# Down projection with stationary activations and natural output rows, in an eight-core FFN and convolution kernel

## The chip, the cores and the metric

The kernel runs on the 8 cores of one Trainium2 chip. Every core has TensorE (PE, matmuls, into the accumulators in PSUM), VectorE (DVE), ScalarE (ACT), GpSimd (POOL) and SyncE (SP, which here only issues DMAs). The engines run their own instruction lists in order and wait for each other through semaphores. The metric is the device time in microseconds of the slowest core. Each core takes 16 of the 64 batches (BATCH_SPLIT 4) and 16 of the 32 channels (CHAN_SPLIT 2), so it has 256 rows (batch, channel) of 512 numbers, and no core talks to another.

## What is computed

```python
x = x + L0_ffn(L0_cond(x, cond_weights, itok_0))        # (64, 32, 512)
#   L0_cond: einsum('bct,bcd->bdt', x, W[condition])    mixes the 32 channels
#   L0_ffn:  (silu(x @ gate_w.T) * (x @ up_w.T)) @ down_w.T,  512 -> 1792 -> 512
#            gate_w, up_w, down_w = ternary integers * a scale per output row
x = x + L1_ffn(L1_cond(x, ..., itok_1))
#   L1_cond: causal convolution along t with a kernel per channel from a
#            state-space model (N = 64), + u * D, masked by a length per batch
#   L1_ffn:  fp8-quantized input @ fp8-quantized w.T (512 x 512), quantized output
```

## The kernel before, in words

**Rows and tiles.** The 256 rows of a core are two tiles of 128 rows: tile tt holds 8 of the 16 channels (HT) for all 16 batches. T = 512 is KT = 4 chunks of 128, FF = 1792 is NJ = 14 chunks j of 128.

**First FFN.** The mix matmuls leave y transposed (t on the partitions, rows in the free dimension), split into a high and a low fp32r part by ACT and DVE. For each j PE computes gate(j) and up(j), each 8 matmuls with a 128 x 128 weight block stationary and 256 rows moving (L942). ACT makes silu(j) (L454), DVE multiplies it with up, hidden(j) (L582); ACT copies it to h_hi (L460) and POOL subtracts to get h_lo (L354; for the last j DVE does, L808). Two iterations later (DOWN_LAG) PE does down_proj(j), L959: for four chunks c and two parts, 8 matmuls of 256 columns, with a block of the down weights stationary and h moving, accumulating in the two banks acc. The result is transposed: output index on the partitions.

**Work beside the loop.** DVE also computes the state-space tables (j = 0 to 5), the convolution kernel's parts (j = 7) and the quantization of w1 (j = 9 to 12), in an order written out in side_work; PE's conv_kernel (L979) stands in iteration 7. ACT scales w1 in iterations 7 and 8 (L486). Weights come by DMAs that POOL issues (768 KB per j), the convolution kernel goes to DRAM from SP's queue and returns as Toeplitz blocks, toep, 8 DMAs of 512 KB (L339), in which partition p reads from an address p elements further on.

**The tail.** For tile 0 DVE scales and adds the residual (L859), for tile 1 ACT scales (L514) and POOL adds (L437). ACT makes magnitudes (L510), PE sums them over the partitions by matmuls with ones, behind warm-up matmuls (L986, L994), DVE turns the row sums into powers of two (L864, L865) and scales x1 to z (L871). ACT and DVE split z into two fp16 parts u (L519, L878), reordering them by channel. convolve(tt), L1008, has 96 small matmuls per tile: one per channel, lag block d and part pair, with a Toeplitz block stationary and 16 to 64 columns of u moving. DVE multiplies by the unscale factors (L826) and quantizes (L819, L816, L822), ACT too (L540); last_product (L1023) multiplies by w1 with 48 matmuls of 128 columns per tile, again behind warm-ups; then the output's quantization (L544, L819 to L822), a join by matmuls (L1033), rows_out (L832), and the store (L342, L560).

## Time and profile before

| | us |
|---|---|
| median of 3 runs (lowest, highest) | 91.69 (91.64, 91.82) |
| the profiled execution | 90.93 |
| its span on the slowest core (6) | 89.1 |
| spans of the eight cores | 86.9 to 89.1 |
| PE busy on core 6 | 75.8 (85%) |
| DVE busy | 63.6 (71%) |
| ACT, POOL busy | 31.5, 32.3 |
| DMA | 18.82 MB, 211 GB/s mean |

The span runs from the first to the last instruction of a core; the execution's own time is 1.83 us longer. The busy share of PE is an average over the loop, where it works without a pause, and the tail, where it waits. Names: x is x1, w_raw, w_exp and w_q are w1_raw, w1_exp and w1_q, and x_in is also the buffer in which act_h and z lie. PE stands for matmuls, PEld for the loading of the stationary operand. PEclk is the granted TensorE clock, 1.00 for 2.4 GHz and 0.50 for 1.2 GHz.

### The profile page before, as it was taken

The numbers are of one execution on the slowest core, as the hardware profiler recorded it, in microseconds if no ns is written. First come the engines' busy times: TensorE is split into PE (matmuls) and PEld (weight loads), VectorE is DVE, ScalarE is ACT, GpSimd is POOL, SyncE is SP. The second block draws the span as 40 slices with busy tenths as digits, with TensorE's granted clock in tenths as the row PEclk, the third lists the DMA queues.
The fourth block names the chain that finished last, engine by engine and source line by source line (L and its number), as shares of the span: only waits on it lengthen the run. The fifth ranks groups of instructions, "written<-read, shape, count | busy, mean of one in ns | idle before, by whom it ended". The sixth has DMA issues, their size and how long they took to land.

```text
span 89.1 us, 2170 instructions; the slowest of 8 cores (86.9 to 89.1 us)
## 1 busy us (share of the span) xinstructions
PE 75.8 (85%) x853; PEld 72.4 (81%) x853; DVE 63.6 (71%) x177; ACT 31.5 (35%) x70; POOL 32.3 (36%) x62
## 2 busy tenths in 40 slices
PE   5991999999799998999999999897049979999820
PEld 5971999989699997999999999786039969999610
DVE  0598733889999999472399999558997697633670
ACT  0600053313034460495624123155928312326500
POOL 4299200184679545332054054918306000000000
PEclk9999569999999999999999999999855699999997
DMA  1979999999999999999980898999997100000024
GB/s 19 201 181 337 336 293 307 328 360 329 367 336 338 332 309 347 352 325 336 309 246 9 243 145 85 215 279 336 161 172 225 42 0 0 11 0 0 0 81 155
DMA packets 8986, 18.82 MB, mean 211 GB/s; under 512 B 1552, under 2 KB 6160, under 8 KB 8848
## 3 DMA queue, kind: packets, MB, share of 16 engines
q0 software_dynamic: 2160, 11.01, 38.9%
q1 hardware_dynamic: 6096, 6.71, 32.8%
q10 hardware_dynamic: 720, 0.97, 3.6%
q8 instruction: 6, 0.10, 0.6%
q14 instruction: 4, 0.03, 0.1%
HBM read 18.12 MB, written 0.57 MB: 210 GB/s over the span
## 4 chain that ended last, share of the span: by engine, by line
PE 48%; DVE 31%; DMA 8%; issue 5%; ACT 3%; SPq 1%; DVEq 0%; ACTq 0%
PE ps_gate L942 8%; PE acc L959 8%; DMA x_in<-x_mix 8%; PE ps_up L942 7%; PE ps_misc L1008 4%; PE ps_up L1008 4%; DVE x_in L582 4%; PE ps_gate L1023 3%; PE acc L1023 3%; PE acc L933 3%; DVE u L878 3%; DVE x_in L871 3%; PE ps_misc L933 2%; PE ps_misc L979 2%; PE acc L986 2%
## 5 line engine op out<-in xcount | busy, mean ns | idle before, releaser
L354 POOL TENSOR_TENSOR h_lo<-x_in,h_hi 128x256 fp32r<-128x256 f32 x13 | 11.7, 903 | 19.0 <-ACT h_hi L460 19.0
L959 PE MATMUL acc<-h_hi,ffn_weights 128*128 128x256 f32 x56 | 14.4, 290 | 0.6 <-DVE h_lo L808 0.4
L959 PE MATMUL acc<-h_lo,ffn_weights 128*128 128x256 f32 x56 | 14.0, 282 | 0.0
L460 ACT ACTIVATE h_hi<-x_in 128x256 fp32r<-128x256 f32 x14 | 5.8, 417 | 22.0 <-DVE x_in L582 22.0
L959 PEld LDWEIGHTS acc<-h_hi,ffn_weights 128*128 128x128 f32 x56 | 10.7, 191 | 1.2 <-issue 0.9
L582 DVE SCALAR_TENSOR_TENSOR x_in<-ps_up,param,x_in 128x256 f32<-128x256 f32 x14 | 6.7, 481 | 5.6 <-PE ps_up L942 3.0
L959 PEld LDWEIGHTS acc<-h_lo,ffn_weights 128*128 128x128 f32 x56 | 10.7, 191 | 0.0
L942 PE MATMUL ps_gate<-y_hi,ffn_weights 128*128 128x256 f32 x56 | 9.6, 290 | 0.0
L942 PE MATMUL ps_up<-y_hi,ffn_weights 128*128 128x256 f32 x56 | 9.0, 283 | 0.0
L942 PE MATMUL ps_gate<-y_lo,ffn_weights 128*128 128x256 f32 x56 | 9.0, 283 | 0.0
L942 PE MATMUL ps_up<-y_lo,ffn_weights 128*128 128x256 f32 x56 | 9.0, 283 | 0.0
L942 PEld LDWEIGHTS ps_gate<-y_hi,ffn_weights 128*128 128x128 f32 x56 | 7.8, 191 | 0.3 <-ACT y_hi L496 0.2
L986 PE MATMUL ps_gate<-ones 128*128 128x128 bf16 x81 | 6.9, 262 | 1.0 <-POOL ones L406 1.0
L942 PEld LDWEIGHTS ps_up<-y_lo,ffn_weights 128*128 128x128 f32 x56 | 7.7, 192 | 0.0
L942 PEld LDWEIGHTS ps_up<-y_hi,ffn_weights 128*128 128x128 f32 x56 | 7.7, 192 | 0.0
L942 PEld LDWEIGHTS ps_gate<-y_lo,ffn_weights 128*128 128x128 f32 x56 | 7.7, 192 | 0.0
L454 ACT ACTIVATE x_in<-ps_gate,param 128x256 f32<-128x256 f32 x14 | 6.5, 462 | 3.1 <-PE ps_gate L942 3.0
L350 POOL DMA_DIRECT2D ffn_weights<-weights x13 | 7.2, 574 | 0.0
L986 PEld LDWEIGHTS ps_gate<-ones 128*128 128x128 bf16 x81 | 6.4, 121 | 1.0 <-POOL ones L406 1.0
L1008 PEld LDWEIGHTS ps_up<-u,toep 128*128 128x128 f16 x96 | 5.7, 132 | 1.0 <-issue 1.0
L1008 PE MATMUL ps_up<-u,toep 128*128 128x64 f16 (+3 forms) x96 | 5.7, 250 | 0.8 <-issue 0.8
L519 ACT ACTIVATE u<-x_in 128x256 f16<-128x256 f32 x4 | 5.4, 1349 | 2.7 <-DVE x_in L871 2.5
(166 smaller groups left out, 143.4 us busy)
## 6 DMA issues: line engine op xcount, KB each, us to landing
ffn_weights<-weights POOLq DMA_DIRECT2D x13, 768.0 KB, 14.0
toep<-conv_kernel_padded SPq DMA_DIRECT2D x8, 512.0 KB, 12.3
w_raw<-w SPq DMA_DIRECT2D x1, 1024.0 KB, 11.1
x_in<-x_mix SPq DMA_DIRECT2D x2, 256.0 KB, 5.0
x_in<-x_mix ACTq DMA_DIRECT2D x2, 256.0 KB, 7.2
ffn_weights<-weights POOLq DMA_DIRECT2D x1, 512.0 KB, 6.8
x_residual<-x_rows SPq DMA_DIRECT2D x1, 512.0 KB, 8.8
ffn_weights<-weights POOLq DMA_DIRECT2D x1, 256.0 KB, 9.4
```

What stands on the lines that cost most here:

```text
L350: pool.dma_start(w_all[:, j, :, :], weights[j, :, :, :]).then_inc(s_w[j], 16)
L354: nc.gpsimd.tensor_tensor(h_lo[:, j % HBUFS, :], act_h[:, j % HBUFS, :], h_hi[:, j % HBUFS, :].bitcast(F32), ALU.subtract).then_inc(s_hlo, 1)
L454: A(act_h[:, j % HBUFS, :], pg[j % 2][:, 0:ROWS], ACT.Silu, scale=gate_sc[:, j:j + 1]).then_inc(s_silu, 1)
L460: A(h_hi[:, j % HBUFS, :], act_h[:, j % HBUFS, :], ACT.Copy).then_inc(s_hhi, 1)
L519: A(u_chunks(0, tt, n), scaled_chunks(tt, n), ACT.Copy).then_inc(s_u0, 1)
L582: V.scalar_tensor_tensor(act_h[:, j % HBUFS, :], pu[j % 2][:, 0:ROWS], up_sc[:, j:j + 1], act_h[:, j % HBUFS, :], ALU.mult, ALU.mult).then ...
L933: last = M(mix_banks[k][:, g * P:(g + 1) * P], x_in[:, g, k * P:(k + 1) * P], mix_w[:, g, :], start=True, stop=True)
L942: last = M(ps[:, 0:ROWS], w[:, j, k, :], (y_hi, y_lo)[part][:, k, :], start=(part == 0 and k == 0), stop=(part == 1 and k == KT - 1))
L959: last = M(acc_chunk(c), down_w[:, j, c * P:(c + 1) * P], h[:, j % HBUFS, :], start=(j == 0 and part == 0 and first), stop=(j == NJ - 1 an ...
L986: M(ps[:, 0:P], ones[:, :], ones[:, :], start=True, stop=True)
L1008: last = M(ps[:, hn, d * B:KT * B], toep[:, kp, h, T - (d + 1) * P:T - d * P], u[:, part, h, 0:KT - d, :].rearrange("p c b -> p (c b)"), s ...
L1023: last = M(last_banks[tt][n][:, co * P % (T // 2):co * P % (T // 2) + P], w1_q[:, c, co * P:(co + 1) * P], q[:, c, tile_cols(tt)], start=( ...
```

## The change

1. **Down projection.** h is stationary (128 rows of one tile) and the down weights move, 512 columns at a time: down_proj(tt, j) has 2 matmuls instead of 4 + 4, and acc[tt] holds tile tt with rows on the partitions. h_hi and h_lo of every j stay, in the place of the gate weights already used.
2. **Tile 1 deferred.** In the loop only tile 0 is projected. Behind it come down(0,12), tile 1 for j = 0 to 4 (DOWN_BETWEEN), down(0,13), and tile 1 for j = 5 to 13.
3. **Row sums.** A row's magnitude sum is now along the free dimension: ACT's Abs with accum_out, and three one-column steps of DVE. The column scale down_s comes as a row, broadcast to all partitions by a DMA (down_row), and multiplying by it and adding the residual are two DVE instructions per half, for both tiles.
4. **Transposes for u.** z is transposed by PE in fp32, 4 blocks per tile (turn), and ACT and DVE read u's parts from PSUM. The powers of two are spread over the columns by one matmul (spread_row_powers), and copied by ACT for POOL.
5. **Layouts.** The convolution kernel in DRAM has four channels next to each other (kpad, toep: [.., T, HS]); a Toeplitz block is read by PE with a step of 4 elements, each DMA piece is 4 KB instead of 1 KB, and the convolution's output in PSUM has runs of 16 batches where its columns lay 4 apart.
6. **Last product.** q is stationary and w1 moves, 24 matmuls of 256 columns per tile; output rows are natural, so the store and the residual load (now from x_mix, one DMA per tile) need no reordering.
7. **Warm-ups.** Those before the row sums and the last product go (WARM_SUM, WARM_LAST); 12 matmuls stand before each convolution.

```diff
+        h_hi, h_lo = (w_all[:, :, 0, n * ROWS:(n + 1) * ROWS] for n in range(2))
-        toep = sb("toep", [P, PARTS, H, T], F16)
+        toep = sb("toep", [P, PARTS, NHS, T, HS], F16)
...
-        WARM_START, WARM_SUM, WARM_LAST = 37, (20, 24), (20, 8)
+        WARM_START, WARM_CONV = 37, 12
+        DOWN_BETWEEN = 5
...
-            sp.dma_start(xr[:, :, :], x_rows).then_inc(s_xr, 16)
+            for tt in range(TILES):
+                own = bass.AP(tensor=x_mix.tensor, offset=tt * HT * T, ap=[[T, HT], [CH * T, B], [1, T]])
+                sp.dma_start(xr[:, tt, :], own).then_inc(s_xr[tt], 16)
             sp.dma_start(eye_f[:, :], eye).then_inc(s_eyel, 16)
+            sp.dma_start(down_row[:, :], bass.AP(tensor=down_s.tensor, offset=0, ap=[[0, P], [1, T]])).then_inc(s_ds, 16)
...
-                    src = bass.AP(tensor=kpad, offset=(r * H + hs * HS) * KPAD, ap=[[1, P], [KPAD, HS], [1, T]])
-                    sp.dma_start(toep[:, r, hs * HS:(hs + 1) * HS, :], src).then_inc(s_toep[hs], 16)
+                    src = bass.AP(tensor=kpad, offset=(r * NHS + hs) * KPAD * HS, ap=[[HS, P], [1, T * HS]])
+                    sp.dma_start(toep[:, r, hs, :, :].rearrange("p t i -> p (t i)"), src).then_inc(s_toep[hs], 16)
...
             def magnitudes(tt, n):
-                A(abs_x[:, tt, half_cols(n)], x1[:, tt, half_cols(n)], ACT.Abs).then_inc(s_abs, 1)
+                act.wait_ge(s_x1, 2 * tt + n + 1)
+                A(abs_x[:, half_cols(n)], x1[:, tt, half_cols(n)], ACT.Abs, accum_out=abs_sum[:, tt, n:n + 1]).then_inc(s_abs, 1)
             def first_part(tt, n):
-                act.wait_ge(s_us, 2 * tt + n + 1)
-                A(u_chunks(0, tt, n), scaled_chunks(tt, n), ACT.Copy).then_inc(s_u0, 1)
+                act.wait_ge(s_turn, 2 * tt + n + 1)
+                A(u_chunks(0, tt, n), turned(tt, n), ACT.Copy).then_inc(s_u0, 1)
...
+            def residual_sums(tt):
+                dve.wait_ge(s_acc, tt + 1)
+                for n in range(2):
+                    step(V.tensor_tensor(x1[:, tt, half_cols(n)], acc[tt][:, half_cols(n)], down_row[:, half_cols(n)], ALU.mult))
+                    dve.wait_ge(s_xr[tt], 16)
+                    V.tensor_tensor(x1[:, tt, half_cols(n)], x1[:, tt, half_cols(n)], xr[:, tt, half_cols(n)], ALU.add
+                                    ).then_inc(s_x1, 1)
...
-                for c in range(KT):
...
+                for part, h in enumerate((h_hi, h_lo)):
+                    last = M(acc[tt][:, :], h[:, j, tile_cols(tt)], down_w[:, j, :], start=(j == 0 and part == 0),
+                             stop=(j == NJ - 1 and part == 1))
...
-                                last = M(ps[:, hn, d * B:KT * B], toep[:, kp, h, T - (d + 1) * P:T - d * P],
-                                         u[:, part, h, 0:KT - d, :].rearrange("p c b -> p (c b)"),
+                                last = M(ps[:, hn, d:KT, :], toep[:, kp, hs, T - (d + 1) * P:T - d * P, hn],
+                                         u[:, part, h, 0:KT - d, :],
...
-            for j in range(NJ - DOWN_LAG, NJ):
-                down_proj(j)
-
+            down_proj(0, NJ - 2)
+            for j in range(DOWN_BETWEEN):
+                down_proj(last, j)
+            down_proj(0, NJ - 1)
+            for j in range(DOWN_BETWEEN, NJ):
+                down_proj(last, j)
```

How it moves instructions, in three places. First PE at the end of the loop, from up(13) on, before: the loop's last down projection (8 matmuls for j = 11), then j = 12, whose first waits for h_lo(12), and so on.

```order
L942 MATMUL ps_up1<-y_lo,ffn_weights 128x256 x4
L959 MATMUL acc0<-h_hi,ffn_weights 128x256 [waits hidden_lo_ready,hidden_hi_ready]
L959 MATMUL acc0<-h_lo,ffn_weights 128x256
L959 MATMUL acc0<-h_hi,ffn_weights 128x256
L959 MATMUL acc0<-h_lo,ffn_weights 128x256
L959 MATMUL acc1<-h_hi,ffn_weights 128x256
```

The same place now: a pair of 512 columns for j = 11, the pair for j = 12 with its wait, and behind it the first of tile 1.

```order
L926 MATMUL ps_up1<-y_lo,ffn_weights 128x256 x4
L940 MATMUL acc0<-ffn_weights 128x512 [waits hidden_lo_ready,hidden_hi_ready]
L940 MATMUL acc0<-ffn_weights 128x512
L940 MATMUL acc0<-ffn_weights 128x512 [waits hidden_lo_ready,hidden_hi_ready]
L940 MATMUL acc0<-ffn_weights 128x512
L940 MATMUL acc1<-ffn_weights 128x512 [waits hidden_lo_ready,hidden_hi_ready,first_down_weights_loaded]
```

Tile 1's matmuls have left the loop and stand behind the wait for h_lo(12) (its operands, h_hi and h_lo, carry the name ffn_weights now, since they lie there). Second, PE between down projection and convolution, before:

```order
L986 MATMUL ps_gate0<-ones 128x128 x19
L991 MATMUL ps_gate0<-least,ones 128x128
L994 MATMUL ps_gate0<-abs_x,ones 128x128 [waits x1_magnitudes_ready] x4
L986 MATMUL ps_gate1<-ones 128x128 x24
L991 MATMUL ps_gate1<-least,ones 128x128
L994 MATMUL ps_gate1<-abs_x,ones 128x128 [waits x1_magnitudes_ready] x4
L1008 MATMUL ps_up0<-u,toep 128x64 [waits toeplitz_loaded0,u_second_ready,hidden_ready]
```

And now, the last pair of tile 1 first, for tile 0:

```order
L940 MATMUL acc1<-ffn_weights 128x512 [waits last_hidden_lo_ready,hidden_hi_ready]
L940 MATMUL acc1<-ffn_weights 128x512
L973 MATMUL ps_misc0<-eye_f,x_in 128x128 [waits x1_scaled,kernel_evacuated,eye_loaded]
L973 MATMUL ps_misc0<-eye_f,x_in 128x128
L973 MATMUL ps_misc1<-eye_f,x_in 128x128 [waits x1_scaled]
L973 MATMUL ps_misc1<-eye_f,x_in 128x128
L979 MATMUL ps_gate0<-eye_f,row_pow 128x128 [waits row_scales_ready,silu_ready]
```

The row sums of both tiles are gone; tile 1's transposes stand behind convolution 1. Third, DVE in the tail: tile 1's sums, which ACT and POOL did, are DVE's, and stand behind tile 0's second parts of u.

```order
L844 TENSOR_TENSOR x1<-acc0,down_row 128x256 [waits accumulator_done,down_scale_loaded]
L846 TENSOR_TENSOR x1<-x1,x_residual 128x256 [waits residual_loaded0,vector_step]
...
L852 SCALAR_TENSOR_TENSOR row_sum<-abs_sum 128x1 [waits x1_magnitudes_ready]
L853 TENSOR_SCALAR row_pow<-row_sum 128x1 [waits vector_step]
L855 TENSOR_SCALAR row_scale<-row_pow 128x1 [waits vector_step]
L857 TENSOR_SCALAR x_in<-x1,row_scale 128x256 [waits vector_step]
...
L862 TENSOR_TENSOR u<-ps_misc0,u 128x8x32 [waits u_first_ready]
L862 TENSOR_TENSOR u<-ps_misc1,u 128x8x32 [waits u_first_ready]
L844 TENSOR_TENSOR x1<-acc1,down_row 128x256 [waits accumulator_done]
```

DVE had four L859, L864, L865, two L871 and two L878 for tile 0 here, and for tile 1 only L864 to L878.

## Rows read from the trace of the kernel before

**Rows 1.** The list of cores: span and mean granted clock, the slowest core.
```profile
core 6: 89.1 us, clock 0.935
```

**Rows 2.** The chain of waits in order of time: start us, us, what.
```profile
35.75 1.94 PE ps_misc L979 x64
...
54.20 0.97 PE ps_up L942 x8
...
58.77 1.13 PE ps_gate L986 x20
...
76.47 1.13 PE acc L986 x20
...
82.06 1.35 PE ps_gate L1023 x24
```

**Rows 3.** Timeline of DVE, 43 to 58 us: start, us, instruction, idle before.
```profile
43.67 0.48 DVE L582 SCALAR_TENSOR_TENSOR x_in<-ps_up,param,x_in 128x256 f32<-128x256 f32 x1 [2.40 <-PE ps_up L942]
...
55.20 0.48 DVE L582 SCALAR_TENSOR_TENSOR x_in<-ps_up,param,x_in 128x256 f32<-128x256 f32 x1
56.16 1.27 DVE L808 TENSOR_TENSOR h_lo<-x_in,h_hi 128x256 fp32r<-128x256 f32 x1 [0.48 <-ACT h_hi L460]
```

**Rows 4.** Timelines of ACT (from 41 us) and POOL (from 54 us).
```profile
41.63 1.32 ACT L486 ACTIVATE w_raw<-w_raw,scales 128x512 f32<-128x512 f32 x2
...
54.68 1.20 POOL L354 TENSOR_TENSOR h_lo<-x_in,h_hi 128x256 fp32r<-128x256 f32 x1 [2.13 <-ACT h_hi L460]
```

**Rows 5.** Groups by line and form: out<-in, count | busy us, mean ns | idle.
```profile
L1008 PE MATMUL ps_misc<-u,toep 128*128 128x64 f16 x24 | 2.6, 236 | 0.6 <-DVE u L878 0.6
L1008 PE MATMUL ps_misc<-u,toep 128*128 128x16 f16 x24 | 1.8, 178 | 0.0
L1023 PE MATMUL acc<-q_coarse,w_q 128*128 128x128 fp8e4 x16 | 1.5, 219 | 0.0
L519 ACT ACTIVATE u<-x_in 128x256 f16<-128x256 f32 x4 | 5.4, 1349 | 2.7 <-DVE x_in L871 2.5
L878 DVE TENSOR_TENSOR u<-x_in,u 128x256 f16<-128x256 f32 x4 | 5.0, 1360 | 0.1
L826 DVE TENSOR_TENSOR x_in<-ps_misc,w_exp 128x256 f32<-128x256 f32 x2 | 0.9, 426 | 1.2 <-PE ps_misc L1008 1.2
L544 ACT ACTIVATE x_in<-acc,scales 128x256 f32<-128x256 f32 x2 | 0.9, 473 | 1.7 <-PE acc L1023 1.7
L819 DVE TENSOR_SCALAR w_exp<-x_in 128x256 f32<-128x256 f32 x8 | 2.3, 291 | 4.1 <-ACT x_in L544 4.0
```

**Rows 6.** Timeline of PE's matmuls: the mix stage, and the convolutions.
```profile
6.09 0.61 PE L933 MATMUL ps_misc<-mix_w,x_in 128*128 128x128 f32 x4
8.55 0.71 PE L933 MATMUL acc<-mix_w,x_in 128*128 128x128 f32 x4 [1.85 <-DMA x_in<-x_mix]
...
66.33 5.73 PE L1008 MATMUL ps_up<-u,toep 128*128 128x64 f16 x96 [0.78 <-issue]
72.64 3.83 PE L1008 MATMUL ps_misc<-u,toep 128*128 128x64 f16 x96 [0.58 <-DVE u L878]
```

**Rows 7.** Core 6's stretches: length, busy PE, PEld, DVE, ACT, POOL; PEclk, DMA, GB/s.
```profile
8.50:11.00 2.50, 2.45 (x15) 2.46 (x16) 2.11 (x14) 0.00 (x0) 0.76 (x3) 0.67 1.09 340
...
62.00:65.00 3.00, 0.00 (x0) 0.00 (x0) 2.89 (x4) 2.80 (x3) 1.24 (x1) 0.83 1.02 173
66.30:71.00 4.70, 4.67 (x73) 4.70 (x74) 3.32 (x6) 2.70 (x2) 1.51 (x1) 0.52 0.51 156
```

**Rows 8.** SP's timeline; stretches as in rows 7: two of core 6, one of core 1.
```profile
48.09 12.62 SPq L339 DMA_DIRECT2D toep<-conv_kernel_padded  x8
...
38.00:46.00 8.00, 8.00 (x70) 8.00 (x69) 4.48 (x7) 5.14 (x12) 2.82 (x3) 1.00 1.03 320
51.00:55.00 4.00, 4.00 (x36) 4.00 (x35) 3.96 (x4) 1.53 (x4) 1.52 (x2) 1.00 1.15 140
...
70.00:72.00 2.00, 1.62 (x41) 1.62 (x42) 1.85 (x8) 0.83 (x2) 0.00 (x0) 1.00 1.12 242
```

More of the change, by code:

```diff
@@ L194, in build_program @@
         s_par = sem("param_loaded")
-        s_xr = sem("residual_loaded")
+        s_xr = [sem(f"residual_loaded{n}") for n in range(TILES)]
         s_w1l = sem("w1_loaded")
@@ L954, in down_proj @@
                     pe.wait_ge(s_hll, 1)
-                for c in range(KT):
-                    first, end = c * ROWS % T == 0, (c + 1) * ROWS % T == 0
-                    for part, h in enumerate((h_hi, h_lo)):
-                        last = M(acc_chunk(c), down_w[:, j, c * P:(c + 1) * P], h[:, j % HBUFS, :],
-                                 start=(j == 0 and part == 0 and first), stop=(j == NJ - 1 and part == 1 and end))
-                    if j == NJ - 1 and end:
-                        last.then_inc(s_acc, 1)
-                if j < NJ - 1:
-                    last.then_inc(s_down, 1)
+                for part, h in enumerate((h_hi, h_lo)):
+                    last = M(acc[tt][:, :], h[:, j, tile_cols(tt)], down_w[:, j, :], start=(j == 0 and part == 0),
+                             stop=(j == NJ - 1 and part == 1))
+                if j == NJ - 1:
+                    last.then_inc(s_acc, 1)
             def channel_bound():
@@ L1019, in last_product @@
                 for n in range(2):
[L1020 to L1024 removed]
+                    for i, q in enumerate(parts):
+                        for c in range(KT):
+                            last = M(last_banks[tt][n][:, 0:T // 2], q[:, c, tile_cols(tt)], w1_q[:, c, half_cols(n)],
+                                     start=(i == 0 and c == 0), stop=(i == len(parts) - 1 and c == KT - 1))
                     last.then_inc(s_f1, 1)
@@ L1116 @@
         bs, hs = slice(b0, b0 + B), slice(h0, h0 + H)
-        x = a["x"][bs]
+        own = list(range(h0, h0 + H))
+        order = own + [c for c in range(CH) if c not in own]
+        x = a["x"][bs][:, order]
         cond = a["itok_B_0_15"][bs].reshape(G, GB).T.repeat(CH, axis=0)
@@ L1149 @@
         b0, h0 = core // CHAN_SPLIT * B, core % CHAN_SPLIT * H
-        rows = res.results[core]["out_rows"].reshape(P, TILES, KT, B, HT).transpose(3, 1, 4, 2, 0)
+        rows = res.results[core]["out_rows"].reshape(HT, B, TILES, T).transpose(1, 2, 0, 3)
         full[b0:b0 + B, h0:h0 + H] = rows.reshape(B, H, T)
```

223 lines of the change are left out of this document (102 added, 121 removed).

## The prediction

> **What bounds the kernel now.** I read the list of cores first [rows 1]: the profiled execution took 90.93 us and its slowest core, 6, spans 89.1, so 1.83 us lie around the span; the median of the runs, 91.69, is 0.76 above that execution. I work on core 6 and carry the difference over to the median. Then the chain of waits in order of time [rows 2]. Up to 35.7 us it runs through DVE, which makes the state-space tables; there PE starts conv_kernel, and from then to 55.2 us the chain is matmuls, 0.12 us per 256 columns (8 in 0.97). DVE's own timeline [rows 3] shows how little that means: from hidden(9) at 43.67, ahead of which it idled 2.40 us, to the end of hidden(13) at 55.68, DVE works without a listed gap, on hidden(j) and on the quantization of w1. Loop and DVE end together. After it everything is a serial tail: the down projection ends at 58.77, convolution 1 starts at 66.33, convolution 2 at 72.64 and ends at 76.47, the last product at 83.41, and 5.7 us of output steps and store follow [rows 2, 6].
>
> **The loop: shorter on PE, hardly shorter in time.** An iteration costs PE 24 x 0.12 = 2.88 us. With one tile's down projection inside, 1.92 stays and two matmuls of 512 columns come. No row has 512 columns. Four times the last product's 128 columns (1.35 / 24 = 0.056) are 0.225, twice the 256 of the loop 0.24 [rows 2]; I take 0.227, so 0.45 for two, and keep 0.21 to 0.24. DVE's chain up to 35.7 contains no down projection, so nothing is gained before it: PE waits there some 1.7 us more. From 37.69, the end of conv_kernel: 0.45 + 6 x 2.37 puts down(0,11)'s end at 52.4. But h_lo(12) comes through DVE, ACT and POOL, and DVE can move up only by what its gap before hidden(9) allows: ACT scales w1 there (1.32 us from 41.63) and runs silu(9) behind it [rows 4]. So hidden(9) comes about 0.75 earlier, not 2.4. Then hidden(13) ends at 54.9, h_lo(12) on POOL (54.68 + 1.20 now) at 55.1, h_lo(13) on DVE (56.16 + 1.27 now) at 56.7 [rows 3, 4]. **PE stands idle from 52.4 to 55.1**: down(0,12) is queued ahead of the five deferred pairs that could fill the hole.
>
> **After the loop.** From 55.15 PE has 32 matmuls of 512 columns: 14 up to down(0,13), so acc0 is ready at 58.4, and 18 more of tile 1 up to 62.5, against 58.77 for both tiles now: **+3.7**. Beside those last 4.1 us DVE does tile 0: two products from PSUM at 0.43, two sums between 0.29 and 0.43 (a clip from SBUF, the product from PSUM; 0.33 taken) end at 60.0; ACT's Abs with its sum 0.47 to 0.7, three one-column steps at an estimated 0.2, less than the 0.29 of a clip of 256 columns, two scalings at 0.29 [rows 5]: 61.9. PE is later by 0.6, so all of this is hidden, and costs what exceeds 0.6 if it is slower.
>
> Then four fp32 transposes. Four fp32 matmuls of 128 columns take 0.61 us with their pipeline [rows 6], and I take that. ACT writes u in runs of 16 elements and DVE likewise, where today neighbours in the source land 64 elements apart: 1.35 (ACT) and 1.36 us (DVE) per half, against 0.47 and 0.43 for plain ones of the same size [rows 5]. The first half overlaps the transposes: u is complete at 64.35. From the end of down to the convolution is 1.9 us instead of 66.33 - 58.77 = 7.56: **-5.7**. The row sums on PE with their warm-up, and POOL's two adds, are gone from that path. Bounds: 1.5 if both take 0.35 a half, 5 if they stay at 1.35.
>
> **Convolution.** A matmul of 64 columns lasts 236 ns, one of 16 lasts 178, but one of the last product's 128 columns lasts only 219 [rows 5]; the second tile's 96 take 3.83 us, 40 ns each [rows 6]. Their output columns lie four fp32 apart in PSUM; in the new layout they lie in runs of 16. At the last product's 0.44 ns a column, 64 cost 28 ns; the shorter ones hit a floor the rows do not show apart. I take 28 ns for all: 2.7 us per tile. Bounds: 18 (the columns alone) and 40 (no gain). Convolution 1 ends at 67.05. DVE does tile 1's sums from 64.35 and its scaling to 67.6; transposes to 68.05, ACT to 68.65, DVE to 69.15. Convolution 2 starts at 69.2, 4.85 us after convolution 1 instead of 6.31: **-1.45**; it takes 2.7 instead of 3.83: **-1.15**. Tile 0 is quantized at 70.9, tile 1 at 73.1, both before the last product wants them (71.9, 74.6), so no wait takes the place of the two warm-ups (20 matmuls, 1.13 us, and 8) that go [rows 2]. 48 matmuls of 256 columns at 0.11 are 5.3 us, where 76.47 to 83.41 was 6.94: **-1.65**. What follows is unchanged.
>
> +3.7 - 5.7 - 1.45 - 1.15 - 1.65 = -6.25.
>
> **The clock gives part back.** After 1.85 us of waiting for x the granted clock averaged 0.67 in the slice behind; after PE had stood idle from 62 to 65 it was at 0.5, averaging 0.52 over 66.3 to 71, so 4.5 us at 1.2 GHz [rows 6, 7]. The new hole of 2.7 us lies between the two. I take 3 us at half speed on the slowest core, **+1.5**, on the 32 matmuls that are the path. (Should it fall already at the wait of 1.7 us before conv_kernel, PE is slower where it has 2.7 us to spare, and the later hole shrinks.) Sum -4.75; 0.2 for semaphores that I have not counted: span 84.5, 86.4 for such an execution, **87.1** for the median.
>
> **The Toeplitz loads** start at 48.1 on SP's queue and moved 140 GB/s in 51 to 55, where weights, in 6 KB pieces, had made 320; core 1 still moved 242 in 70 to 72 [rows 8]. Now their last part is wanted at 70.6. Pieces grow from 1 to 4 KB; the new 256 KB row of scales goes ahead on SP's queue and costs up to 0.8 us (at 320 GB/s). At 320 they end at 62; at the old pace at 71 to 74.
>
> The Trainium skill, "SBUF — State Buffer", section "Door 1", has 16-byte lines in SBUF that want two hits each, and 8-byte ones in PSUM, where a non-contiguous pattern slows matmuls. With the second the 236 ns of 64 columns agree; by the first the new stationary operand, one fp16 in four, just has its two hits and loads free, which no run here shows.
>
> **Rivals.** (a) No clock loss on the slowest core: 87.1 - 1.5 = 85.6. For it: the hole may be shallower than worked out; against: 1.85 us sufficed at the start.
> (b) The convolution gains nothing, 40 ns stay, being the weight load: 192 x 12 ns, +2.3, 89.4. Against: 64 columns lasting longer than 128.
> (c) The Toeplitz parts come late, at the old pace: 0 to 3 us, 1.5 typical, 88.6. For it: the same 5 KB is still read by all partitions.
> (d) **Slower**: toep is now read one element in four, and if such a load goes only at the pace of the loop's fp32r pairs of load and matmul (0.12 [rows 2]), 192 matmuls cost 92 ns more than forecast: +17.7, 104.8. It decides from 28 + 4600/192 = 52 ns a matmul. No row reads weights with a step, so nothing speaks against it.
> (e) Deferring does nothing: that PE waits and then has tile 1's matmuls ahead of the transposes. This is in my sum; without the other edits it alone would give +3.7 and the clock.
>
> **Chances.** Forecast, 86.3 to 88: 0.48; (a) 0.20; (b) 0.12; (c) 0.10; (d) 0.08, half of it beyond break-even; other ways 0.02. The range leaves out (d) and the ends of (a) and (c): 85.2 to 89.6. A measurement of this kernel can tell some 0.2% from no change; faster by more 0.92, within 0.02, slower 0.06.
>
> **What would show it.** On core 6: hidden(13) ending at 54.5 to 55.4; PE idle 2 to 3 us before down(0,12) and the clock at 0.5 behind it; 0.21 to 0.24 us per matmul of 512 columns; u at 0.4 to 0.5 us a half; 2.6 to 2.9 us for 96 convolution matmuls; Toeplitz traffic over before 66. The prediction is wrong if a convolution takes over 3.8 us at full clock, if PE waits for the Toeplitz loads, or if DVE and not PE is late at the first transpose.

## The result, and the profile after

The changed kernel takes 88.77 us (median of 4 runs, 88.29 to 89.89) against 91.75 for the kernel before on the same chip: a ratio of 0.970, 95% interval 0.963 to 0.977. On a second chip it took 89.48 against 92.3, 0.967 (0.956 to 0.978). I had forecast 87.1 in a range of 85.2 to 89.6: the direction and the range held, but the gain is 3.0 us where I had forecast 4.6. In some executions of each of these kernels the cores of one die show a lower clock than the others and the time is some per cent longer: the ratios leave these out, the medians below do not.

The list of cores of the changed kernel, profiled in an execution of 88.97 us; of before only core 6 stands in [rows 1].

```profile
core 0: 84.0 us, clock 0.975
core 1: 82.0 us, clock 0.993
core 2: 84.0 us, clock 0.980
core 3: 84.8 us, clock 0.980
core 4: 86.3 us, clock 0.970
core 5: 84.3 us, clock 0.980
core 6: 84.0 us, clock 0.980
core 7: 83.7 us, clock 0.987
```

The cores differ by 4.3 us although they do the same work, and the slowest one alone is the time. The forecast span was 84.5; two cores exceed it, core 4 by 1.8. The chain of waits of core 4, in order of time (start us, us, what), against [rows 2]:

```profile
36.08 1.95 PE ps_misc L958 x64
...
54.68 1.19 POOL ffn_weights L359
...
75.48 1.33 PE acc L1007 x12
...
79.43 1.32 PE ps_misc L1007 x12
```

The timeline of PE's matmuls, same core (start, us, instruction, idle before), against [rows 6]:

```profile
56.01 9.15 PE L940 MATMUL acc<-ffn_weights 128*128 128x512 f32 x32 [2.61 <-POOL ffn_weights L359]
65.00 0.60 PE L973 MATMUL ps_misc<-eye_f,x_in 128*128 128x128 f32 x4
...
66.64 3.37 PE L993 MATMUL ps_up<-u,toep 128*128 128x64 f16 x96 [0.15 <-DVE u L862]
70.44 0.41 PE L973 MATMUL acc<-eye_f,x_in 128*128 128x128 f32 x2 [0.43 <-DVE x_in L857]
...
72.12 3.36 PE L993 MATMUL ps_gate<-u,toep 128*128 128x64 f16 x96 [0.15 <-DVE u L862]
```

And four stretches of core 4 (length, busy PE, granted clock, DMA share, GB/s), against [rows 7]:

```profile
52.70:56.00 3.30, 0.70 (x2) 1.00 0.51 130
...
57.20:60.60 3.40, 3.40 (x9) 0.50 0.97 220
60.60:65.20 4.60, 4.60 (x22) 1.00 1.01 352
...
72.10:75.50 3.40, 3.38 (x98) 1.00 0.02 5
```

The hole ahead of down(0,12) is there, 2.61 us; behind it the clock stands at 0.5 (1.2 GHz) for 3.4 us, in which 8 matmuls of 512 columns begin, where 19 begin in the 4.6 us behind it (the counts above hold those that reach into a stretch, and the first transposes). Stage by stage, from those rows:

| stage | before, core 6 | forecast | after, core 4 |
|---|---|---|---|
| conv_kernel starts at | 35.75 | 35.75 | 36.08 |
| to the end of the down projections | 23.02 | 28.25 | 29.08 |
| to the start of convolution 1 | 7.56 | 1.85 | 1.48 |
| start of convolution 1 to start of 2 | 6.31 | 4.85 | 5.48 |
| convolution 2 | 3.83 | 2.7 | 3.36 |
| last product | 6.94 | 5.3 | 5.27 |
| the rest | 5.7 | 5.9 | 5.55 |

The misses are +0.33 in the start (other cores and executions start it anywhere from 33.4 to 37.0), +0.83 in the loop's end, +0.63 between the convolutions and +0.66 in a convolution. Against them stand -0.37 between the down projections and convolution 1 and -0.35 at the end. Another 0.8 lies around the span (2.67 us in this execution, 1.83 in that of before). This part varies between executions of both kernels, 1.8 to 3.2 us before and 1.8 to 2.7 after, so it is no term of the change.

### The profile page after: what moved, and what is told of

Read it like the earlier page. It is cut to its first block, busy times and chain, and to the rows that moved or that the text cites. A ratio compares the mean times of both kernels' runs of the same rounds, so it can differ in the third digit from the quotient of the medians.

```text
span 86.3 us, 1887 instructions; the slowest of 8 cores (82.0 to 86.3 us)
## 1 busy us (share of the span) xinstructions
PE 72.9 (85%) x703; PEld 65.7 (76%) x703; DVE 60.5 (70%) x183; ACT 27.0 (31%) x72; POOL 30.9 (36%) x59
## 4 chain that ended last, share of the span: by engine, by line
DVE 38%; PE 32%; issue 9%; DMA 8%; ACT 6%; POOL 3%; SPq 1%; DVEq 1%; ACTq 0%; POOLq 0%
PE acc L940 11%; DMA x_in<-x_mix 8%; DVE x_in L568 5%; PE ps_gate L993 4%; PE acc L917 3%; PE acc L1007 3%; PE ps_misc L1007 3%; POOL ffn_weights L359 3%; PE ps_misc L917 2%; PE ps_misc L958 2%; DVE w_raw L783 2%; DVE w_exp L774 2%; DVE u L862 2%; PE ps_gate L926 2%; ACT w_raw L481 2%
## 5 line engine op out<-in xcount | busy, mean ns | idle before, releaser
L940 PE MATMUL acc<-ffn_weights 128*128 128x512 f32 x56 | 17.1, 435 | 3.7 <-POOL ffn_weights L359 3.7
L359 POOL TENSOR_TENSOR ffn_weights<-x_in,ffn_weights 128x256 fp32r<-128x256 f32 x13 | 11.9, 913 | 18.5 <-ACT ffn_weights L455 18.5
L940 PEld LDWEIGHTS acc<-ffn_weights 128*128 128x128 f32 x56 | 10.7, 209 | 6.5 <-issue 4.8
L455 ACT ACTIVATE ffn_weights<-x_in 128x256 fp32r<-128x256 f32 x14 | 5.8, 417 | 23.6 <-DVE x_in L568 23.6
L440 POOL TENSOR_TENSOR w_exp<-w_raw,x_in 128x512 f32<-128x512 f32 x2 | 2.6, 1288 | 12.2 <-ACT x_in L514 12.2
L965 PE MATMUL ps_gate<-ones 128*128 128x128 bf16 x49 | 5.0, 290 | 1.0 <-POOL ones L411 1.0
L917 PE MATMUL acc<-mix_w,x_in 128*128 128x128 f32 x16 | 4.5, 438 | 1.2 <-DMA x_in<-x_mix 1.2
L965 PEld LDWEIGHTS ps_gate<-ones 128*128 128x128 bf16 x49 | 4.6, 137 | 1.0 <-POOL ones L411 1.0
L917 PEld LDWEIGHTS acc<-mix_w,x_in 128*128 128x128 f32 x16 | 3.8, 327 | 1.7 <-DMA x_in<-x_mix 1.7
L805 DVE TENSOR_SCALAR w_exp<-x_in 128x256 f32<-128x256 f32 x8 | 3.0, 372 | 2.4 <-ACT x_in L530 2.4
```

The costliest lines, as they stand in the source:

```text
L359: nc.gpsimd.tensor_tensor(h_lo[:, j, :], act_h[:, j % HBUFS, :], h_hi[:, j, :].bitcast(F32), ALU.subtract).then_inc(s_hlo, 1)
L455: A(h_hi[:, j, :], act_h[:, j % HBUFS, :], ACT.Copy).then_inc(s_hhi, 1)
L805: return V.tensor_scalar(dst, zv, SMALL, -SMALL, ALU.min, ALU.max)
L917: last = M(mix_banks[k][:, g * P:(g + 1) * P], x_in[:, g, k * P:(k + 1) * P], mix_w[:, g, :], start=True, stop=True)
L940: last = M(acc[tt][:, :], h[:, j, tile_cols(tt)], down_w[:, j, :], start=(j == 0 and part == 0), stop=(j == NJ - 1 and part == 1))
L965: M(ps[:, 0:P], ones[:, :], ones[:, :], start=True, stop=True)
```

## The experiments

Single executions scatter by over 1 us, since the slowest of eight cores decides. So beside the medians I use a steadier measure: each core's span less the start of its conv_kernel (core 4 above: 86.3 - 36.08 = 50.2), as the mean of eight cores. I call it **the second part**. It is 53.4 before, and 49.6 and 50.6 in two executions of the changed kernel, so the mean core gained 2.8 to 3.8 us. Each group of runs below had the kernel before beside it, at 92.3 to 92.4 us.

| kernel | median us | second part, mean (least to most) |
|---|---|---|
| before | 91.75, 92.3 | 53.4 (52.9 to 54.6) |
| changed | 88.77, 89.48 | 49.6, 50.6 (48.5 to 52.8) |
| warm_hole | 89.26 | 50.2 (49.3 to 51.1) |
| in_loop | 87.82 | 49.8 (48.4 to 50.9) |
| fill_hole | 87.44 | 48.7 (47.0 to 51.0) |
| loop_first | 85.42 | 47.9 (47.2 to 48.6) |
| kernel_first | 85.89 | 47.7 (47.0 to 49.5) |
| turn_inside | 86.64 | 47.8 (47.5 to 48.4) |
| warm_factors | 85.34 | 47.0 (46.9 to 47.2) |
| all_three | 85.26 | 46.6 (46.4 to 47.3) |

The first run is the changed kernel again, beside three others.

> The changed kernel itself, run beside the three below so that they can be compared on one chip. Every theory expects 88.3 to 89.3 us, down(0,12) beginning at 55.5 to 56.1 after 2 to 3 us of idle PE, and the granted clock at half speed somewhere in 53 to 61 us on most cores.

It took 89.48 us (88.68 to 89.62), a little over what was expected. Four of its cores have the half-speed stretch behind the hole, and four have one that I had not looked for, behind the start of conv_kernel (one of them, core 5, has both). That one comes up again below. Core 2 had neither in the loop, but PE stood still for 1.94 us inside its convolution 2, and the clock fell to 0.5 in that wait: the convolution took 5.83 us, and the core has the longest second part, 52.8.

### The hole, the clock and the order of the down projections

**fill_hole** gives PE tile 1's pairs while it waits.

```diff
-        DOWN_BETWEEN = 5
+        DOWN_BEFORE, DOWN_BETWEEN = 6, 8
...
+            for j in range(DOWN_BEFORE):
+                down_proj(last, j)
             down_proj(0, NJ - 2)
-            for j in range(DOWN_BETWEEN):
+            for j in range(DOWN_BEFORE, DOWN_BETWEEN):
                 down_proj(last, j)
```

> Six deferred pairs of tile 1 (2.8 us of matmuls) stand ahead of down(0,12), two between it and down(0,13), six behind. Theory 1 (the hole of 2.6 us ahead of down(0,12) and the half-speed clock behind it eat the missing gain): acc0 is complete at 57.9 to 58.3 instead of 61.15, tile 0 is scaled 3.85 us later, the transposes begin at 61.8 to 62.3 instead of 65.0, no half-speed stretch in 53 to 61, and the time is 85.6 to 86.2, 2.7 to 3.2 us under the changed kernel. Theory 2 (the tail hangs on something else, the Toeplitz loads that land until 66 to 69.5): the transposes come early, but the convolutions wait for their weights and the time is 87.5 to 88.8.

87.44 us, 0.950 of before (0.940 to 0.961), 2.0 under the changed kernel beside it: theory 1 by its mechanism, theory 2 by part of its price. Core 0, then core 4, PE's timeline:

```profile
52.26 8.02 PE L940 MATMUL acc<-ffn_weights 128*128 128x512 f32 x33
61.06 0.63 PE L973 MATMUL ps_misc<-eye_f,x_in 128*128 128x128 f32 x4 [0.79 <-DVE x_in L857]
...
68.22 3.36 PE L993 MATMUL ps_gate<-u,toep 128*128 128x64 f16 x96 [0.15 <-DVE u L862]
```

```profile
67.62 1.20 PE L993 MATMUL ps_gate<-u,toep 128*128 128x64 f16 x32 [0.52 <-DMA toep<-conv_kernel_padded]
70.28 0.67 PE L993 MATMUL ps_gate<-u,toep 128*128 128x32 f16 x16 [1.45 <-issue]
71.45 1.90 PE L993 MATMUL ps_gate<-u,toep 128*128 128x64 f16 x48 [0.50 <-DMA toep<-conv_kernel_padded]
```

On core 0 the down projections run without a gap, the transposes wait 0.8 us for DVE and not for PE, and the second part is 47.0, 2.6 under the mean of the changed kernel. On core 4 the tail has become earlier than its data: PE waits for a Toeplitz part ahead of each half of convolution 2, 0.52 and 0.50 us. The longest gap, 1.45 us, is another: it stands ahead of the 33rd of the 96 matmuls, where the kernel has no wait, and the profile names nothing that ended it. Four of eight cores have a gap of 0.4 to 1.5 us at that same matmul (1, 4, 5 and 6); cores 4 and 6 also wait for Toeplitz parts, and core 4 is the slowest. On the 20 cores of all runs that have it (0.3 us or more), the last Toeplitz load landed behind the gap or at most 1.3 us ahead of its end, and where the loads land early (kernel_first and the runs built on it) it is gone. That ties it to the late loads; what holds PE there is not shown. The late tail of the changed kernel had mostly hidden this; core 2 of after_again, above, shows the same gap at the same matmul. The time, 87.44, lies just under theory 2's range.

**warm_hole** moves nothing and only keeps PE busy in the hole.

```diff
+            pe.wait_ge(s_kev, 2)
+            warm_up(pm[1], 50)
             down_proj(0, NJ - 2)
```

> 50 matmuls without use (some 2.8 us at full clock) stand ahead of down(0,12); no work is moved. It prices the clock alone. Theory 1 (the half-speed stretch behind the hole costs some 1.7 us on the slowest core): the stretch is gone, the 32 matmuls of 512 columns take 7.5 us instead of 9.15, the time is 87.0 to 87.5. Rival (the clock falls on its own in that stretch, for power, whatever PE did before): the stretch stays and the time is 88.5 to 89.2.

The stretch behind the hole is gone on all eight cores, as theory 1 has it: cores 0 and 6 end their down projections 27.5 us after conv_kernel's start, where the changed kernel's cores with the stretch need 29.1. So the stretch costs 1.6. Yet the time stayed at 89.26, next to the rival's range, for two reasons. Cores 5 and 7 kept their clock throughout and still ended at 28.3 and 28.7: they had waited 0.8 and 1.2 us for weights in the loop, and the 50 matmuls, a fixed piece of work, came behind that wait. And four cores fell to half speed behind the start of conv_kernel and core 6 at its second transposes, and the two slowest cores of the profile, 3 (87.2 us) and 6 (86.7), are among them. A core that keeps its clock gains nothing for the time while another loses it elsewhere.

**in_loop** undoes the deferral.

```diff
-                    down_proj(0, j - DOWN_LAG)
+                    for tt in range(TILES):
+                        down_proj(tt, j - DOWN_LAG)
...
-            down_proj(0, NJ - 2)
-            for j in range(DOWN_BETWEEN):
-                down_proj(last, j)
-            down_proj(0, NJ - 1)
-            for j in range(DOWN_BETWEEN, NJ):
-                down_proj(last, j)
+            for j in (NJ - 2, NJ - 1):
+                for tt in range(TILES):
+                    down_proj(tt, j)
```

> Tile 1's down projection goes back into the loop, both tiles one after the other as in the kernel before, with everything else as changed. Theory 1 (the deferral as ordered here costs more than it gives): PE fits 2.85 us per iteration beside DVE as before, both accumulators are complete at 58.2 to 58.8, the transposes begin at 62.0 to 62.5 instead of 65.0; PE then waits 3.3 us for DVE, so the clock may be at half speed in convolution 1: 85.5 to 87.5. Rival (the deferral is what gives the gain, since the loop gets shorter): the loop's end moves later by over 1 us and the time is 88.8 to 90.

87.82 us, 0.952 of before (0.939 to 0.965), in 87.25 to 88.07 where the changed kernel beside it took 88.68 to 89.62: the medians are 1.7 us apart. By the second part the gain is 0.8 (49.8 against 50.6), and against the first execution of the changed kernel (49.6) there is none. So the rival, that the deferral brings the gain, is out. That it costs something, theory 1, is likely, but how much is open. hidden(9) comes 7.80 us behind conv_kernel's start instead of 7.62, so the shorter loop had been worth 0.18 us. The down projections end at 22.9 us instead of 27.5 to 29.1. PE then waits 3.1 us for DVE, the clock falls around convolution 1 on seven cores, three cores wait for Toeplitz parts (0, 2 and 3), and seven have the gap ahead of the 33rd matmul of convolution 2, 0.45 to 1.6 us. These losses take back much of what the earlier down projections give.

### The Toeplitz loads

**kernel_first** takes fill_hole and issues the 32 KB write of the padded kernel ahead of the residual loads.

```diff
-            sp.wait_ge(s_w[8], 16)
+            sp.wait_ge(s_ksb, 1)
+            sp.dma_start(kpad[:, :, 0:T, :].rearrange("r g (a b) i -> a (r g) (b i)", b=L2),
+                         k_parts[:, :, :].rearrange("p r (g n) -> p (r g) n", g=NHS)).then_inc(s_kdr, 16)
             for tt in range(TILES):
...
-            sp.wait_ge(s_ksb, 1)
-            sp.dma_start(kpad[:, :, 0:T, :].rearrange("r g (a b) i -> a (r g) (b i)", b=L2),
-                         k_parts[:, :, :].rearrange("p r (g n) -> p (r g) n", g=NHS)).then_inc(s_kdr, 16)
             sp.wait_ge(s_kdr, 32)
```

> fill_hole, with the write of the padded convolution kernel issued ahead of the two residual loads, the identity and the row of down scales on SP's queue instead of behind them. Theory 1 (the Toeplitz loads start late because that small write lands only with the 0.8 MB ahead of it): SP's wait of 10.3 us for the write falls under 4, the first Toeplitz load is issued at 42 to 46 us instead of 51.9, the last lands at 62 to 66, no core's PE waits for one, and the time is 86.0 to 86.8 against fill_hole's 87.44. Rival (the loads are bound by the bandwidth that weights and w1 share until 50 us): they start earlier but end at 68 to 71 as before, and the time is fill_hole's within 0.3 us.

85.89 us, second part 47.7, and no core's PE waits for a Toeplitz part or has the gap inside convolution 2: theory 1, with 0.1 us more gain than expected. The first load goes at 45.5 to 46.9, where 42 to 46 was expected. SP's waits, of core 4 in the changed kernel and here (engine, line, what it waited for, us):

```profile
SPq L344 <- DMA conv_kernel_padded<-k_parts: 10.3, 1, 10.3
```

```profile
SPq L342 <- DMA conv_kernel_padded<-k_parts: 2.9, 1, 2.9
```

The DMA row of 40 slices over 55 to 75 us (tenths of busy) of the same two shows when the loads end, at 68.5 and at 65.5:

```profile
DMA  7889997998989999899989899720000000001000
```

```profile
DMA  9958999999996968888530000000010000000000
```

Over all cores the wait for the write is 7.5 to 9.8 us before, 10.3 to 12.4 in the changed kernel and up to 4.8 here. In the changed kernel the row of scales, which I had priced at 0.8 us at most, and a second residual load stand ahead of that write, and its wait is some 2 us longer than before. No run takes them away one at a time, so their shares are not shown. The Trainium skill, "DMA: Bandwidth & Descriptors", section "Queues, rings and completion order", says that a DMA's semaphore increment is a strongly ordered write that lands only after every earlier write of that DMA engine, on whatever queue; the waits agree with it, since the wait for the small write went up and down with what was issued ahead of it.

### The convolution's two layouts

Two kernels change one layout each and multiply other elements than the kernel should.

```diff
-                                last = M(ps[:, hn, d:KT, :], toep[:, kp, hs, T - (d + 1) * P:T - d * P, hn],
+                                last = M(ps[:, hn, d:KT, :], toep[:, kp, hs, :, :].rearrange("p t i -> p (t i)")[:, (hn + 1) * T - (d + 1) * P:(hn + 1) * T - d * P],
```

> The changed kernel, with the stationary operand of the convolution matmuls read as 128 neighbouring fp16 instead of every fourth one; other elements are multiplied, so this part of the result is another one. It prices the step. Theory 1 (the step in the weights is what keeps a convolution at 35 ns a matmul): 96 matmuls in 2.6 to 2.9 us. Rival (they are bound by their moving columns and the number of matmuls): 3.3 to 3.4 us as now.

```diff
-                    ps = conv_banks[hs][:, 0:HS * KT * B].rearrange("p (c h b) -> p h c b", h=HS, b=B)
+                    ps = conv_banks[hs][:, 0:HS * KT * B].rearrange("p (c b h) -> p h c b", h=HS, b=B)
```

> The changed kernel, with the output columns of the convolution matmuls four fp32 apart in PSUM, as in the kernel before, instead of in runs of 16; the columns of different channels land in other places, so this part of the result is another one. It prices the output's layout. Theory 1 (the layout in PSUM is what made the kernel before take 40 ns a matmul): 96 matmuls in 3.8 to 3.9 us. Rival (the layout of the output costs nothing, and the gain has come from elsewhere): 3.3 to 3.4 us.

PE's timeline of convolution 2, plain weights (core 3), then spread output (core 4):

```profile
70.15 2.66 PE L993 MATMUL ps_gate<-u,toep 128*128 128x64 f16 x96 [0.15 <-DVE u L862]
```

```profile
69.44 4.09 PE L993 MATMUL ps_gate<-u,toep 128*128 128x64 f16 x96 [0.15 <-DVE u L862]
```

The groups of weight loads and of 64-column matmuls, of the changed kernel (core 4, 56 to 82 us), then plain weights, then spread output (count, busy us, mean ns):

```profile
L993 PEld LDWEIGHTS ps_gate<-u,toep 128*128 128x128 f16 x96 | 3.3, 118 | 0.3 <-DVE u L862 0.3
...
L993 PE MATMUL ps_gate<-u,toep 128*128 128x64 f16 x24 | 2.1, 199 | 0.2 <-DVE u L862 0.2
```

```profile
L993 PEld LDWEIGHTS ps_gate<-u,toep 128*128 128x128 f16 x96 | 2.6, 96 | 0.3 <-DVE u L862 0.3
```

```profile
L993 PE MATMUL ps_gate<-u,toep 128*128 128x64 f16 x24 | 2.7, 240 | 0.2 <-DVE u L862 0.2
```

| 96 matmuls, us | output 4 fp32 apart | output in runs of 16 |
|---|---|---|
| weights neighbouring | 3.83 (before) | 2.66 |
| weights every fourth fp16 | 4.09 | 3.36 (changed) |

They took 89.23 and 90.65 us (the second in a single run). Theory 1 holds in both. The output's layout is worth 1.17 us, the 1.15 that I had forecast; reading every fourth weight gives 0.70 of it back. A weight load lasts 118 ns instead of 96, the matmul itself 199 ns instead of the 236 of [rows 5]. Start to start of the convolutions stayed at 5.46 with the plain weights, so for convolution 1 the step costs nothing: DVE is later than PE there.

### The copies of the kernel's parts

**plain_parts** writes them as the kernel before did.

```diff
-                step(V.tensor_copy(channels_last(k_parts[:, 0, :]), channels_first(k_all[:, :])))
-                V.tensor_tensor(channels_last(k_parts[:, 1, :]), channels_first(k_all[:, :]), channels_last(k_parts[:, 0, :]), ALU.subtract).then_inc(s_ksb, 1)
+                step(V.tensor_copy(k_parts[:, 0, :], k_all[:, :]))
+                V.tensor_tensor(k_parts[:, 1, :], k_all[:, :], k_parts[:, 0, :], ALU.subtract).then_inc(s_ksb, 1)
```

> The changed kernel, with the two parts of the convolution kernel written by DVE in the order in which they are read, as in the kernel before, not with the channel innermost; the channels come out mixed, so this part of the result is another one. Times are from the first matmul of conv_kernel on the same core, on cores whose clock stays at full speed behind it. Theory 1 (hidden(9) comes only 0.31 us earlier than before, 7.62 instead of 7.92, and not 0.75, because the two copies with the channel innermost take 2.33 us instead of 1.53 and hold back hidden(8)): hidden(8) begins at 4.2 to 4.5 instead of 5.03, hidden(9) at 6.9 to 7.2, h_lo(12) at 17.9 to 18.2 instead of 18.62. Rival (ACT's scaling of w1 and its silu(9), or POOL, set hidden(9)): it stays at 7.5 to 7.7.

DVE's timeline of the kernel before (core 6), of the changed kernel (core 4), then of this one (core 3):

```profile
38.60 0.42 DVE L770 CAST k_parts<-k_all 16x512 f16<-16x512 f32 x1
39.06 1.11 DVE L771 TENSOR_TENSOR k_parts<-k_all,k_parts 16x512 f16<-16x512 f32 x1
```

```profile
38.93 0.74 DVE L756 CAST k_parts<-k_all 16x512 f16<-16x512 f32 x1
39.71 1.59 DVE L757 TENSOR_TENSOR k_parts<-k_all,k_parts 16x512 f16<-16x512 f32 x1
41.10 0.45 DVE L568 SCALAR_TENSOR_TENSOR x_in<-ps_up,param,x_in 128x256 f32<-128x256 f32 x1
43.69 0.48 DVE L568 SCALAR_TENSOR_TENSOR x_in<-ps_up,param,x_in 128x256 f32<-128x256 f32 x1 [2.14 <-ACT x_in L451]
```

```profile
37.92 1.11 DVE L757 TENSOR_TENSOR k_parts<-k_all,k_parts 16x512 f16<-16x512 f32 x1
39.23 0.48 DVE L568 SCALAR_TENSOR_TENSOR x_in<-ps_up,param,x_in 128x256 f32<-128x256 f32 x1 [0.20 <-ACT x_in L451]
41.85 0.48 DVE L568 SCALAR_TENSOR_TENSOR x_in<-ps_up,param,x_in 128x256 f32<-128x256 f32 x1 [2.14 <-ACT x_in L451]
```

hidden(8) begins 4.61 us behind conv_kernel's start instead of 5.03, hidden(9) 7.23 instead of 7.62, h_lo(12) 18.22 instead of 18.62, on all six cores that keep their clock there. That is theory 1 in its direction; all three stay just outside the expected bounds, since ACT's silu(8) is next in line (the 0.20 in the row above). In the time it gave nothing (89.6 in one run): with everything earlier, two cores wait for Toeplitz parts and five have the gap inside convolution 2.

### The wait ahead of conv_kernel

**warm_factors** fills it, on top of kernel_first.

```diff
             def conv_kernel():
+                warm_up(acc[1], 24)
                 pe.wait_ge(s_fac, 4)
```

> kernel_first, with 24 matmuls without use (1.35 us) on PE just ahead of conv_kernel, in the wait of 1.5 us for the factor tables. Theory 1 (that wait is what drops the clock at 34 to 39 us on some cores of each execution, which costs 1.05 us, and 2.5 us where it lasts twice as long): no core is at half speed in 33 to 45 us, hidden(8) comes at 5.03 us behind conv_kernel's start on all eight cores, and the median is 84.4 to 85.2 with less spread between runs than kernel_first's 84.6 to 87.6. Rival (the clock drops there for another reason than the wait): cores at half speed in 33 to 45 us remain, and the median stays at 85.5 to 86.3.

85.34 us, 0.938 of before (0.929 to 0.946), 0.1 over the expected range, with runs from 84.48 to 85.62 where kernel_first's went, on another chip, from 84.55 to 87.6. Theory 1: no core falls in that stretch, and the second part is the same on all eight within 0.3 us. The same stretch on two cores of the changed kernel, core 2 and core 1 (busy PE, clock, DMA share, GB/s):

```profile
36.50:39.90 3.40, 3.40 (x16) 0.51 1.05 334
```

```profile
36.50:39.90 3.40, 3.40 (x29) 1.00 1.02 322
```

Both waited 1.5 us for the tables; core 2 lost its clock and core 1 did not. In nine profiled executions 71 of the 72 cores have that wait, of 1.3 to 1.7 us, and 28 of them fell there, 9 for twice as long; of the 40 cores of five kernels with a wait of 0.6 us at most (before: 0.5) none did, nor did the 72nd, which had 0.2. Core 2's hidden(8) comes 6.06 us behind conv_kernel instead of 5.03, and all that follows is as much later.

### The gap between the convolutions

**turn_inside** takes kernel_first and puts tile 1's transposes between the halves of convolution 1. It also drops the second 12 warm-ups and has the change in DVE's order that all_three, below, makes alone.

```diff
-            convolve(0)
+            convolve(0, (0,))
             pe.wait_ge(s_x1, 2)
             turn(last)
             spread_row_powers(last)
+            convolve(0, (1,))
             pe.wait_ge(s_pc, 1)
-            warm_up(conv_banks[2], WARM_CONV)
             convolve(last)
```

> kernel_first, and beside it half of tile 1's residual sums ahead of the second parts of u of tile 0 on DVE, and tile 1's transposes between the two halves of convolution 1, without the second 12 warm-ups. Theory 1 (convolution 2 waits for a chain of DVE, PE, ACT and DVE that can lie beside convolution 1): start to start of the convolutions falls from 5.5 to between 3.6 and 4.2 us, the time is 84.4 to 85.4. Rival (the DVE chain of tile 1 is longer than half a convolution, so that PE waits inside convolution 1 instead): start to start 4.6 to 5.4 and the time 85.8 to 86.6.

The rival holds, with 86.64 us. Core 5, PE's timeline:

```profile
61.51 1.76 PE L992 MATMUL ps_up<-u,toep 128*128 128x64 f16 x48 [0.15 <-DVE u L860]
64.53 0.41 PE L972 MATMUL acc<-eye_f,x_in 128*128 128x128 f32 x2 [1.26 <-DVE x_in L855]
...
67.35 3.51 PE L992 MATMUL ps_gate<-u,toep 128*128 128x64 f16 x96
```

PE waits for DVE inside convolution 1, and on six cores the clock falls behind that wait. From start to start of the convolutions it is 5.3 us on the two cores that keep their clock and 5.5 to 6.3 on the others. The second part is 47.8, against 47.7 without the edit.

**all_three** leaves the transposes where they are and changes DVE's order alone, on top of warm_factors.

```diff
-            def residual_sums(tt):
+            def residual_sums(tt, parts=range(2)):
                 dve.wait_ge(s_acc, tt + 1)
-                for n in range(2):
+                for n in parts:
...
             scaled_rows(0)
+            residual_sums(last, (0,))
             second_parts(0)
-            residual_sums(last)
+            residual_sums(last, (1,))
```

> warm_factors, and half of tile 1's residual sums ahead of the second parts of u of tile 0 on DVE; the transposes of tile 1 stay behind convolution 1, so PE gets no wait inside it. Theory 1 (start to start of the convolutions is set by DVE's chain for tile 1, of which 0.9 us moves into DVE's wait for tile 0's transposes): 5.48 us falls to 4.7 to 5.1, and the time is 0.4 to 0.7 under warm_factors, 84.0 to 84.7. Rival (PE's transposes and the u copies behind convolution 1 set it alone): start to start at least 5.2, the time within 0.2 of warm_factors.

Core 2, convolution 1 and 2:

```profile
61.22 3.36 PE L993 MATMUL ps_up<-u,toep 128*128 128x64 f16 x96 [0.15 <-DVE u L860]
...
66.11 3.37 PE L993 MATMUL ps_gate<-u,toep 128*128 128x64 f16 x96 [0.15 <-DVE u L860]
```

Start to start 4.89 instead of 5.48, the second part 0.5 shorter: theory 1 in the trace. The medians, 85.26 and 85.34, cannot tell it: the time alone would be the rival's. By its trace it is the fastest of the kernels, 3 to 4 us of second part under the changed kernel; by its time it is 7 us under the one before (ratio 0.939, 0.926 to 0.952).

### What the deferral is worth in itself

**loop_first** is in_loop with kernel_first's order of loads.

> in_loop, with the write of the padded convolution kernel issued early as in kernel_first. It prices the deferral itself, without the late Toeplitz loads. Theory 1 (a deferral in the right order fills PE's waits in the tail and keeps the clock up, so it is worth something after all): both accumulators are complete 22 to 23 us after the start of conv_kernel, PE then waits over 3 us for DVE, convolution 1 runs partly at half speed on most cores, end to end it is 48.0 to 48.6 us from the start of conv_kernel, and the time is 86.0 to 87.0, over warm_factors' 85.34. Rival (the order of the down projections no longer matters once the Toeplitz loads are early, since DVE sets the tail either way): 47.0 to 47.6 us and 84.8 to 85.6.

85.42 us, outside theory 1's bounds and inside the rival's: in the time the deferral, even in the right order, gains nothing that I can tell from 85.34. The mechanism of theory 1 is there, though. The down projections end at 22.9, PE waits 3.1 us, and six cores run the transposes and convolution 1 at half speed; the second part, 47.9, is 0.9 longer than warm_factors', between the bounds of the two theories. Its cores happened to start conv_kernel early in this execution (mean 34.1, against 34.9), and it needs no filler ahead of conv_kernel. In the time, the deferral gives back what it takes, and no more that I can show.

## Why the prediction was right, and where it was wrong

**Right, by their rows.** The hole (2.61 us; 2.7 forecast) and the fallen clock behind it; the down projections' end behind both; the four transposes in 0.60; u copies at 0.38 and 0.42 us a half instead of 1.35; down to convolution in 1.5 us instead of 7.56; no wait in place of the warm-ups, the last product in 5.27; DVE's chain for tile 0 in 3.55 us (3.5 forecast), done at 64.70, 0.46 ahead of PE. Rival (a) came on cores 0, 1 and 7, which decide nothing: the hole was 1.4 to 1.6 us there (shallower, as its condition says), and no fall followed it. Rival (b) came by half, (d) did not. (c) did not come in the first execution; in after_again the gap inside convolution 2 came on cores 2 and 3 (1.94 and 0.36 us).

**"So hidden(9) comes about 0.75 earlier"** was the first failed step: it comes 0.31 earlier (7.61 behind conv_kernel's start; 7.92 before), and h_lo(12) with it. The step took the copies of the kernel's parts as they were. In the new layout they take 2.33 us instead of 1.53 and hold hidden(8); plain_parts gave 0.4 of the missing 0.44 back. That is half of the 0.83 at the loop's end. The rest is 0.2 of clock (3.4 us at half speed instead of 3) and 0.2 of matmuls (9.15 - 1.7 in 32 is 0.233 us each, where I took 0.227: its 0.21 to 0.24 held).

**"I take 28 ns for all"** missed by 7 ns, and I had named the doubt only as a cliff (rival d). The layout of the output did just what was forecast; the step in the weights took 0.7 us back. By the Trainium skill's rule, "SBUF — State Buffer", section "Door 1", two hits in a 16-byte line would have made that load free; the 118 ns against 96 say that it is not. With neighbouring weights a matmul starts every 26 ns (convolution 2 begins at 70.15 there and the last product behind it at 72.67; the difference over 96). The Trainium skill, "TensorE: Matmul & The Clock Gate", section "Wait — 56ns, not 53.3ns?", has a floor of about 25 ns from start to start, however few the columns; with 29 for the 64 columns its estimate is the same 26.

**"DVE does tile 1's sums from 64.35 and its scaling to 67.6"** failed on length: it took from 66.50 to 70.56, 4.1 us instead of 3.25. Part of that lay in the sum itself: for the same steps of tile 0 the prediction had taken 3.5 (58.4 to 61.9), and they measured 3.55. The other 0.5 is one instruction. Core 4, DVE's timeline, then POOL's:

```profile
66.50 0.41 DVE L844 TENSOR_TENSOR x<-acc,down_row 128x256 f32<-128x256 f32 x1
66.95 0.94 DVE L846 TENSOR_TENSOR x<-x,x_residual 128x256 f32<-128x256 f32 x1
...
69.26 0.16 DVE L852 SCALAR_TENSOR_TENSOR row_sum<-abs_sum 128x1 f32<-128x1 f32 x1 [0.58 <-ACT abs_x L506]
...
69.94 0.62 DVE L857 TENSOR_SCALAR x_in<-x,row_scale 128x256 f32<-128x256 f32 x2
```

```profile
66.32 1.29 POOL L440 TENSOR_TENSOR w_exp<-w_raw,x_in 128x512 f32<-128x512 f32 x1 [8.01 <-ACT x_in L514]
```

One sum takes 0.94 us instead of 0.42, while POOL's product of 1.29 us runs beside it. It is so on all eight cores, and in all_three, where the other sum of tile 1 stands beside that product, it is the other sum that takes 0.94. So DVE, not PE, sets the start of convolution 2: all_three, by moving 0.9 us of DVE's work, brings that start 0.6 forward.

**"PE is slower where it has 2.7 us to spare"** was wrong where it had not looked: the clock that falls behind the start of conv_kernel costs 1.0 us, because hidden(8) waits there for PE (6.06 against 5.03, above). Nor does the later hole shrink: on core 2 it is 2.61 us as on core 4. The clock did not fall there on core 4 in this execution, but it did on the slowest core of the next one (core 5: 38.3 to 41.7, and again behind the hole).

**"Toeplitz traffic over before 66"** missed too: 68.5 on core 4. The loads started 3.85 us later than before (51.94 against 48.09), 2.7 of it by SP's longer wait and 1.1 because the parts of the kernel came later. It cost this execution nothing, since the tail was late, and would have cost rival (c)'s price in the kernel that I had forecast: fill_hole is that kernel.

**Rival (e)** I put down as part of the sum. The runs say more: without the deferral the kernel is no slower (in_loop: 1.7 us less in the medians, 0.8 less in the second part beside it), so all of the gain is from the other edits: the layouts, the transposes, the row sums and the dropped warm-ups. Only the convolution's two layouts were priced one by one.

## What to carry to other kernels

When work is deferred to fill an engine's tail, put it ahead of the wait that it is to fill, not behind the instruction that waits; an in-order engine cannot reach past it. Price it against not deferring at all, too: here the two came out level in the time. Look at what an edit shortens for the next thing that was hidden by it: here the Toeplitz loads, held back by one small write behind 0.8 MB of loads that nobody needed yet. And with eight cores the slowest decides, so an occasional loss (a clock that falls on one core in three) costs nearly its full price in every run: take away each PE wait that a fall has followed on any core, not only the one in the trace at hand.
